# Two-layer graph network: layer 0's normalisation on GpSimd, and graph 1's first aggregation in two halves of its sources

**Trace summary.** The page is one execution under the profiler, slowest core; times in us unless marked ns, Lnnn a source line. Parts: engine busy times, 40 slices in busy tenths (PEclk is TensorE's granted clock), DMA queues, the critical chain, the costliest instruction groups (busy, mean ns, idle before and its releaser), DMA issues.

```text
span 630.5 us, 12158 instructions
## 1 busy us (share of the span) xinstructions
PE 616.3 (98%) x4200; PEld 570.4 (90%) x4200; DVE 538.3 (85%) x1389; ACT 333.4 (53%) x681; POOL 330.1 (52%) x423
## 2 busy tenths in 40 slices
PE   8998999999999999999999999999999999999995
PEld 6897999999999999989999999999999999899984
DVE  6689798997978889898897979889798997978986
ACT  4555264655646465464655646455464655546434
POOL 1638345483654637445483654647455473624642
PEclk9998999999999999999999999999999999999998
DMA  8512111313023131212323023131211312020001
GB/s 290 211 35 77 42 34 68 118 68 116 3 74 111 68 118 41 93 52 69 118 68 118 1 78 108 67 119 55 93 40 68 118 68 84 2 86 33 29 7 67
DMA packets 14796, 49.05 MB, mean 78 GB/s; under 512 B 2059, under 2 KB 4110, under 8 KB 12686
## 3 DMA queue, kind: packets, MB, share of 16 engines
q1 hardware_dynamic: 11744, 43.79, 19.9%
q10 hardware_dynamic: 2990, 4.49, 2.6%
HBM read 39.85 MB, written 8.42 MB: 77 GB/s over the span
## 4 chain that ended last, share of the span: by engine, by line
PE 85%; DVE 4%; ACT 4%; DMA 2%; issue 2%; POOL 2%; ACTq 0%; POOLq 0%; DVEq 0%
PE bank L360 38%; PE bank L406 13%; PE bank L408 7%; PE bank L328 6%; PE bank L349 4%; PE bank L345 4%; PE bank L344 4%; PE bank L478 2%; PE bank L482 2%; PE bank L479 2%; PE bank L466 2%; ACT alpha L694 1%; ACT alpha L700 1%; DMA si_row<-si_line 1%; PE bank L537 1%
## 5 line engine op out<-in xcount | busy, mean ns | idle before, releaser
L360 PE MATMUL bank<-y_hi,alpha_hi 128*128 128x256 f32 (+1 forms) x512 | 146.0, 285 | 3.3 <-POOL alpha_lo L1184 2.5
L360 PE MATMUL bank<-y_hi,alpha_lo 128*128 128x256 f32 (+1 forms) x512 | 145.5, 284 | 0.0
L360 PE MATMUL bank<-y_lo,alpha_hi 128*128 128x256 f32 x512 | 145.0, 283 | 0.0
L1184 POOL TENSOR_TENSOR alpha_lo<-alpha,alpha_hi 128x512 fp32r<-128x512 f32 x60 | 80.5, 1342 | 90.5 <-ACT alpha_hi L706 88.0
L360 PEld LDWEIGHTS bank<-y_hi,alpha_hi 128*128 128x128 f32 x512 | 98.2, 192 | 6.0 <-POOL alpha_lo L1184 2.9
L360 PEld LDWEIGHTS bank<-y_hi,alpha_lo 128*128 128x128 f32 x512 | 97.9, 191 | 0.6
L360 PEld LDWEIGHTS bank<-y_lo,alpha_hi 128*128 128x128 f32 x512 | 98.2, 192 | 0.0
L360 PE MATMUL bank<-v_hi,p_hi 128*128 128x258 f32 x256 | 73.8, 288 | 0.1
L360 PE MATMUL bank<-v_hi,p_lo 128*128 128x258 f32 x256 | 72.4, 283 | 0.0
L360 PE MATMUL bank<-v_lo,p_hi 128*128 128x256 f32 x256 | 72.0, 281 | 0.0
L929 DVE TENSOR_TENSOR alpha<-alpha,adj_sb 128x512 f32<-128x512 f32 x64 | 58.7, 918 | 3.7 <-ACT alpha L700 3.7
(11 more groups left out here) (148 smaller groups left out, 1859.6 us busy)
## 6 DMA issues: line engine op xcount, KB each, us to landing
adj_sb<-in_adj_t_dram SPq DMA_DIRECT2D x16, 1024.0 KB, 4.7
x_sb<-in_x_dram SPq DMA_DIRECT2D x16, 512.0 KB, 4.2
out_dram<-shared SPq DMA_DIRECT2D x15, 512.0 KB, 3.7
xt<-in_x_t_dram SPq DMA_DIRECT2D x14, 512.0 KB, 5.3
si_row<-si_line ACTq DMA_DIRECT2D x14, 256.0 KB, 3.5
xt<-in_x_t_dram SPq DMA_DIRECT2D x4, 256.0 KB, 5.3
shared<-in_w_all_dram ACTq DMA_DIRECT2D x2, 256.0 KB, 4.5
out_dram<-shared SPq DMA_DIRECT2D x2, 256.0 KB, 2.4
```

The costliest lines, as they stand in the source:

```text
L360: last = pe.matmul(dst[:, 0:y.shape[-1]], a[:, j, nodes(t)], y[:, j, :], start=(j == 0 and n == 0), stop=(j == T - 1 and n == 2))
L1184: pool.tensor_tensor(alpha_lo[:, at.slot(1), t, :], alpha[:, t, :], plain(alpha_hi[:, at.slot(1), t, :]), ALU.subtract).then_inc(alpha_lo_ ...
```

**Old kernel.**

- median of three runs: 632.85 us
- the profiled execution's own time: 632.61 us
- its span, first to last instruction: 630.5 us
- mean granted TensorE clock: 0.995
- TensorE busy: 616.3 us, 98% of the span
- VectorE busy: 538.3 us, 85%
- ScalarE busy: 333.4 us, 53%
- GpSimd busy: 330.1 us, 52%
- share of TensorE in the chain that ended last: 85%

**Reference program.**

```python
def layer0(X, A):                          # X: (16, 512, 256), A: (16, 512, 512)
    Xw = X @ Wv + bv
    sj, si = Xw @ aw[:d, 0], Xw @ aw[d:, 0]
    e = leaky_relu(sj[:, None, :] + si[:, :, None] + ab[0], 0.2)
    alpha = A * exp(e)
    transition = alpha / (sum(alpha, axis=-1, keepdims=True) + 1e-12)
    H, Xk = 0, X
    for k in range(3):
        H = H + Xk @ Wk[k] + bk[k]
        Xk = transition @ Xk
    return relu(H)

def layer1(x, adj):
    weight = adj * exp((x @ Wq.T + bq) @ (x @ Wk.T + bk).T)
    return (weight / sum(weight, axis=2, keepdims=True)) @ (x @ Wv.T + bv)

x = layernorm(x + layer0(x, adj))          # (x - mean) / sqrt(var + 1e-5)
x = layernorm(x + layer1(x, adj))
```

**Patch.** The subtraction and multiplication that make `x1` move from VectorE to GpSimd, in every step, straight behind the power of each pair of tiles. In step -1 ScalarE rounds one tile of graph 1's `alpha` instead of two, and GpSimd rounds the first one at the head of step 0. In step 0 the aggregation `ty2` runs over source tiles 0 and 1 for all four target tiles, and then over source tiles 2 and 3.

```diff
--- before.py
+++ after.py
@@ -375,8 +375,15 @@
                             wait(pe, leaky_ready, at.done(1))
                     elif at.is_step(-1) and t == 1:
                         pe.wait_ge(m_copied, 3)
-                    aggregate(TY2[t], a_hi, a_lo, y2_hi, y2_lo, t,
-                              arrive=alpha_tile if t == 0 else None).then_inc(ty2_done, 1)
+                    if at.is_step(0):
+                        aggregate(TY2[t], a_hi, a_lo, y2_hi, y2_lo, t, (0, 1), alpha_tile if t == 0 else None)
+                    else:
+                        aggregate(TY2[t], a_hi, a_lo, y2_hi, y2_lo, t,
+                                  arrive=alpha_tile if t == 0 else None).then_inc(ty2_done, 1)
+                if at.is_step(0):
+                    for t in range(T):
+                        aggregate(TY2[t], a_hi, a_lo, y2_hi, y2_lo, t, (2, 3),
+                                  alpha_tile if t == 0 else None).then_inc(ty2_done, 1)
 
             def xw(at, tiles, parts=("w12", "w0s")):
                 x_hi, x_lo = (x1t_hi, x1t_lo) if at.is_step(-1) else (xt_hi, xt_lo)
@@ -757,8 +764,8 @@
                 if not at.live(0):
                     exp_alpha(3)
                     if at.is_step(-1):
-                        for t in range(ACT_ROUNDED):
-                            round_alpha(t)
+                        wait(act, alpha_hi_ready, at.tile(2, 0))
+                        round_alpha(1)
                 if at.is_step(-2):
                     odd_alpha_hi(3)
 
@@ -958,16 +965,6 @@
                         dve.sem_inc(passed, 1)
                         dve.bn_aggr(mv0[:, t, :], stats0[:, t, :]).then_inc(mv0_ready, 1)
 
-                def norm0(t):
-                    if at.live(1):
-                        if t == 0:
-                            wait(dve, x1_bv_ready, at.done(0))
-                            wait(dve, x1t_done, at.done(0))
-                        if t % 2 == 0:
-                            wait(dve, rstd0_ready, at.chunk(1, t // 2))
-                        dve.tensor_scalar(x1[:, t, :], r[:, t, :], mv0[:, t, 0:1], rstd0[:, t:t + 1],
-                                          ALU.subtract, ALU.mult).then_inc(x1_ready, 1)
-
                 def inverse1(t):
                     if at.live(0):
                         wait(dve, pv_done, at.tile(0, t))
@@ -1016,18 +1013,10 @@
                 stat0(3)
                 if at.is_step(-1):
                     mean_var0(3)
-                    norm0(0)
-                    norm0(1)
                     xw_steps(at, (2,))
-                    norm0(2)
-                    norm0(3)
                     xw_steps(at, (3,))
                 else:
-                    norm0(0)
                     mean_var0(3)
-                    norm0(1)
-                    norm0(2)
-                    norm0(3)
                     if early_mul:
                         a_mul(0)
                 inverse1(0)
@@ -1128,6 +1117,13 @@
 
             def layer0_scale(at, pair):
                 inverse_deviation(at, 1, pair, mv0, mv0_ready, var0, var0_ready, rstd0, rstd0_ready, x1_ready, 2 * pair + 1)
+                wait(pool, rstd0_ready, at.chunk(1, pair))
+                wait(pool, x1_bv_ready, at.done(0))
+                wait(pool, x1t_done, at.done(0))
+                pool.sem_inc(passed, 1)
+                for t in range(2 * pair, 2 * pair + 2):
+                    pool.tensor_scalar(x1[:, t, :], r[:, t, :], mv0[:, t, 0:1], rstd0[:, t:t + 1],
+                                       ALU.subtract, ALU.mult).then_inc(x1_ready, 1)
 
             def layer1_scale(at, pair):
                 inverse_deviation(at, -1, pair, mv1, mv1_ready, var1, var1_ready, rstd1, rstd1_ready, out_ready, T - 1)
@@ -1175,7 +1171,7 @@
                 pool.tensor_tensor(wv_lo[:, :, :], wvt_raw, plain(wv_hi[:, :, :]), ALU.subtract).then_inc(w1_split, 1)
 
             def alpha_split(at, t):
-                if t >= ACT_ROUNDED:
+                if t >= ACT_ROUNDED or at.is_step(0) and t == 0:
                     wait(pool, alpha_ready, at.tile(1, t))
                     wait(pool, ty1_done, at.done(-1))
                     pool.sem_inc(passed, 1)
```

**After the run.** Change in run time: +9.1%.

| | before | after |
|---|---|---|
| median of the runs | 632.82 us (6 runs, 632.11 to 633.41) | 689.17 us (6 runs, 686.17 to 694.50) |
| ratio, 95% interval | | 1.0909 [1.0862, 1.0957] |
| span of the profiled execution | 630.5 us | 687.1 us |
| TensorE busy | 616.3 us | 627.7 us |
| TensorE not busy (span less busy) | 14.2 us | 59.4 us |

The kernel became 56 us slower, 9%. Of the 56.6 us that the span grew, 45.2 are idle time of TensorE, and 11.4 are longer busy time.

The account below looks back on a forecast made before the run. The prediction took TensorE to bound the kernel, by its own waits and its clock. Its sum was 632.85 - 3.0 (step 0) + 4.2 (norms) + 0.2 (closing steps) = 634.3 us, range 630.0 to 637.2 us.

Parts of the forecast that it names:

- TensorE bounds the full steps, and work taken from VectorE is worth nothing by itself: Full steps: TensorE is busy all the time, so only its own waits and its clock count.
- gains 3.0 us, bounded by VectorE's last y1 tile: Step 0: wait and low clock go; gain put at 3.0 us, as VectorE's last y1 tile bounds it at 2.9.
- The wait of 2.07 us and the clock of 0.72 behind it: Step 0: first aggregation waited 2.07 us for GpSimd's last weight tile; low clock over 6 us cost 1.7 us; both expected gone.
- twelve: Step 0: twelve matmuls more ahead of tiles 2 and 3, expected to help remove the wait and the low clock.
- the little more than 2.9: Step 0: gain bounded at 2.9 us, put at 3.0 with a little relief for VectorE.
- GpSimd's pass over 128x512 takes 0.60, so half as wide about 0.4: Norms on GpSimd, full steps: each half-width pass priced at about 0.4 us, from 0.60 for 128x512.
- The wait of 0.1 to 0.5 us a step, likeliest 0.32, in about 13 steps: Full steps, before the transposes: norms end at 157.2 to 157.6, TensorE waits for them; 4.2 us in all.
- the pass as priced: Norms on GpSimd, full steps: a pass of about 0.4 us, with TensorE waiting likeliest 0.32 us a step.
- the loss: Norms on GpSimd: 4.2 us from TensorE's waits in about 13 full steps, and 0.2 in the closing steps.

**Why the prediction was wrong.**

The main cause of the 56 us is one operation. GpSimd's pass that subtracts the mean and multiplies by the inverse deviation takes 1.23 us for 128x256, and stands twice in the chain from the statistics to TensorE's transposes; with `add` in the place of `subtract`, and nothing else changed, it took 0.55 us and the kernel 643.65 us (one run) instead of 689.17. That is 45.5 of the 59.2 us by which the changed kernel is slower than the one with the norms left on VectorE and the rest of the change kept (629.95 us); the other 13.7 stay with the quicker operation.

- **TensorE bounds the full steps, and work taken from VectorE is worth nothing by itself: right.** VectorE's busy time fell by 20 us (538.3 to 518.2) in the changed kernel, and by 18 (to 520.5) with the quickest pass on GpSimd; neither was faster than the 629.95 us with the norms on VectorE.
- **The part of the change in graph 1 (its rounding, and its first aggregation in two halves) gains 3.0 us, bounded by VectorE's last y1 tile: right.** With that part alone the kernel took 629.95 us, 3.2 less than before. The wait of 2.07 us and the clock of 0.72 behind it were gone (clock 1.00 from 56 to 62 us), and the third tile of xw then waited 1.33 us for VectorE's last tile of y1. Two details were off: 18 matmuls more stand ahead of source tile 2, not twelve (24 where there were 6), and VectorE ended that y1 tile 0.35 us earlier (64.09 against 64.44) with the norms still its own, so the little more than 2.9 did not come from relieving it.
- **"GpSimd's pass over 128x512 takes 0.60, so half as wide about 0.4": the step that failed.** Halving the width was sound: multiply-then-add with constants took 0.405 us at 128x256. But the 0.60 belonged to a multiply-and-add with constants, and was carried over to a subtraction with per-partition scalars. In place of 0.4 the pass took 1.23: the scalars add 0.15 (0.405 to 0.558 with multiply and add, 1.079 to 1.228 with subtract and multiply), the subtraction 0.67 (0.558 to 1.228).
- **The wait of 0.1 to 0.5 us a step, likeliest 0.32, in about 13 steps: the mechanism was right, the size followed the wrong pass, and was too small even for the right one.** Two full steps' transposes lay 170.53 - 129.55 = 40.98 us apart, against 37.68 with the norms on VectorE: 3.30 a step, and the transposes of all 16 graphs waited. Of these, 0.55 come with a pass of 0.405 us already (next point). The other 2.75 are the longer passes: the two pairs grew from 0.89 us to 2.44 and 2.43, 3.1 together, less 0.3, as GpSimd's small addition between them took 0.54 with the quick pass and 0.23 here.
- **Even the pass as priced would have cost 0.55 us a step, and not 0.32.** With multiply-then-add by constants the pass took 0.405 us, the step 38.23, and the kernel 637.70 us, 3.4 over the forecast of 634.3 and just past the end of its range, 637.2. On GpSimd the norms stand in line with the powers: in one full step the second pair ended 2.95 us after the last statistics, against 2.07 on VectorE, and TensorE's slack took up only some 0.3 of the difference. A part of it is that VectorE, freed of the norms, begins its next weight tile right then, from 115.72 to 116.61, and GpSimd's small addition ahead of the second power took 0.54 us beside it, where 0.22 is its median. The Trainium skill, SBUF — State Buffer, section "Who interferes with whom", says that a VectorE instruction with two inputs in SBUF contends with a GpSimd instruction that reads SBUF; the trace agrees there, VectorE's multiplication taking 0.89 us where it took 0.69 in the kernel before, but not in every pairing: beside the subtracting pass of the changed kernel it kept its 0.69 (164.76 to 165.45).
- **The clock was left out of the loss.** From graph 1's part alone to the whole change the span grew by 59.4 us: 46.4 of idle time on TensorE (13.0 to 59.4) and 13.0 of longer busy time (614.7 to 627.7). Of the 13.0, 3.3 to 3.6 stand in the kernels with the shorter passes of 0.405 to 0.558 us too (busy 618.0 to 618.3), whose clock was 0.996; the rest, an estimated 9.5 us, goes with the granted clock, which fell to its lower level behind five of the sixteen long waits and behind none of the short ones: it was 0.98 on average with the pass of 1.23 us, 0.97 with 1.08, and 0.996 with 0.55 and with 0.405.

The windows of the changed kernel show both kinds (stretch, its length, busy time and count of TensorE, its weight loads, VectorE, ScalarE and GpSimd, then clock, DMA share, GB/s): a wait that ended in half the clock (first three rows), and the same wait one step later that did not.

```profile
84.00:86.00 2.00, 0.24 (x1) 0.14 (x1) 0.00 (x0) 0.91 (x2) 1.76 (x3) 1.00 0.02 6
86.00:88.00 2.00, 1.03 (x6) 0.97 (x6) 0.00 (x0) 0.41 (x1) 0.91 (x1) 0.70 0.00 0
88.00:90.00 2.00, 2.00 (x11) 2.00 (x10) 1.50 (x4) 1.30 (x3) 0.35 (x1) 0.50 0.00 0
...
127.00:129.00 2.00, 0.33 (x1) 0.14 (x1) 0.00 (x0) 0.64 (x2) 2.00 (x2) 1.00 0.02 8
129.00:131.00 2.00, 1.45 (x13) 1.48 (x14) 0.37 (x1) 1.07 (x3) 0.40 (x1) 1.00 0.00 0
```

Why the one wait costs the clock and the other does not is not settled here. The runs of the changed kernel spread over 8 us with it: the quickest, 686.17 us, had a mean clock of 0.985, and the slowest, 694.50 us, one of 0.976.

**What to carry to other kernels.**

Here a duration could be carried to another width, but not to another operation: before work moves to GpSimd, find a row with the same operation and the same kind of scalars there, or measure one. A chain with only 0.3 us of slack before an engine that is busy all the time has little room for work in line: even a pass as quick as VectorE's (0.405 us) cost 0.55 us a step on GpSimd, where the norms stand in line with the powers. And where a subtraction has to run on GpSimd as a scalar operation, adding the negative may be worth a try: only the addition's time was measured here, a kernel that keeps the result that way was not run.

**What the runs showed of the hardware.**

One `tensor_scalar` pass over 128x256 float32, median of 64 in each trace:

| engine, operations, scalars | pass | kernel |
|---|---|---|
| VectorE, subtract and multiply, columns | 0.407 us | 629.95 us |
| GpSimd, multiply and add, constants | 0.405 us | 637.70 us |
| GpSimd, add and multiply, columns | 0.553 us | 643.65 us |
| GpSimd, multiply and add, columns | 0.558 us | 644.43 us |
| GpSimd, subtract and multiply, constants | 1.079 us | 684.85 us |
| GpSimd, subtract and multiply, columns | 1.228 us | 689.17 us |

All six kernels have the part of the change in graph 1. The subtraction was measured as the first of the two operations, followed by a multiplication. That it costs GpSimd so much was not expected. The Trainium skill, GPSIMD Engine Reference, section "4.1 Engine selection", has one-input elementwise work on GpSimd, in its row on add, multiply and max, at roughly line rate. The second row agrees (0.405 us against VectorE's 0.407); the subtractions take 2.7 to 3.0 times as long as VectorE's pass, and for them the measurement decides. In `tensor_tensor` form the subtraction is not slow in the same way: in the changed kernel the 60 subtractions that give `alpha_lo` took 1.33 us on average for 128x512, 0.67 for each 256 columns, with two inputs.
